# The tail of a chunk, 21 segments one per step, is laid out as eleven groups, most of two segments

**Profile.** One profiled execution on the slowest core, in us unless ns is written; L12 is line 12 of the kernel. 1 busy time (PEld: TensorE's weight loads), 2 busy tenths in 40 slices (PEclk: granted clock), 3 DMA queues, 4 the chain that ended last, 5 costly groups with the idle time before them and its releaser, 6 DMA issues.

```text
span 1695.1 us, 35991 instructions
## 1 busy us (share of the span) xinstructions
PE 1639.6 (97%) x13330; PEld 694.3 (41%) x13330; DVE 1356.4 (80%) x1388; ACT 1269.6 (75%) x2341; POOL 383.0 (23%) x494
## 2 busy tenths in 40 slices
PE   5999999999999999999999999999999999999997
PEld 3534333444434443344434444344434444344435
DVE  7778889887799878987799877988789877987504
ACT  6456778787688777887787777877777876877783
POOL 8344223123002320123101320023201230013200
PEclk9989999999999999999999999999999999999998
DMA  6621121101020010101001010201001010200000
GB/s 185 107 61 47 51 70 51 33 2 20 1 45 2 2 20 15 33 2 21 2 25 22 1 20 8 39 2 21 2 14 33 2 20 2 45 2 1 2 26 13
DMA packets 32587, 45.29 MB, mean 27 GB/s; under 512 B 4340, under 2 KB 19076, under 8 KB 32404
## 3 DMA queue, kind: packets, MB, share of 16 engines
q1 hardware_dynamic: 32416, 43.00, 11.2%
HBM read 27.68 MB, written 14.68 MB: 25 GB/s over the span
## 4 chain that ended last, share of the span: by engine, by line
PE 91%; ACT 3%; DVE 3%; issue 2%; POOL 0%; DMA 0%; ACTq 0%; DVEq 0%; POOLq 0%
PE bank L487 32%; PE bank L468 27%; PE wide L447 11%; PE bank L567 5%; PE bank L576 4%; ACT ring L1024 2%; PE bank L425 2%; PE bank L545 2%; DVE maxes L757 1%; PE bank L458 1%; PE bank L531 1%; PE bank L413 1%; PE bank L496 1%; PE wide L567 1%; PE bank L588 0%
## 5 line engine op out<-in xcount | busy, mean ns | idle before, releaser
L757 DVE TENSOR_REDUCE maxes<-wide 128x2 f32<-128x1024 f32 x1024 | 1236.0, 1224 | 220.0 <-PE wide L447 219.1
L1024 ACT ACTIVATE ring<-bank 128x512 f32<-128x512 f32 x2011 | 1087.8, 596 | 257.2 <-PE bank L468 173.5
L468 PE MATMUL bank<-queries,keys 50*128 50x512 f32 x2011 | 745.5, 448 | 12.0 <-ACT ring L1024 9.3
L447 PE MATMUL wide<-keys,queries 48*128 48x512 f32 x2048 | 745.0, 450 | 6.3 <-DVE maxes L757 6.1
L487 PE MATMUL bank<-ring,values 128*17 128x256 f32 (+1 forms) x7680 | 628.5, 399 | 3.5 <-ACT ring L1024 2.7
L468 PEld LDWEIGHTS bank<-queries,keys 50*128 50x128 f32 x2011 | 307.9, 185 | 471.3 <-ACT ring L1024 320.2
L447 PEld LDWEIGHTS wide<-keys,queries 48*128 48x128 f32 x2048 | 301.5, 185 | 25.7 <-issue 25.2
L487 PEld LDWEIGHTS bank<-ring,values 128*17 128x17 f32 x7680 | 127.2, 95 | 325.1 <-issue 235.3
L1307 POOL TENSOR_TENSOR relu<-relu 128x512 f32<-128x512 f32 x56 | 58.3, 1042 | 251.0 <-ACT relu L1079 250.7
L1229 POOL TENSOR_SCALAR mparts<-maxs 128x16 fp32r<-128x16 f32 x32 | 7.1, 221 | 475.9 <-DVE maxs L765 456.5
L1311 POOL TENSOR_TENSOR hidden<-relu,hidden 128x512 fp32r<-128x512 f32 x56 | 72.0, 1286 | 4.7
(11 more groups left out here) (143 smaller groups left out, 882.4 us busy)
## 6 DMA issues: line engine op xcount, KB each, us to landing
queries<-q_parts SPq DMA_DIRECT2D x96, 128.0 KB, 4.1
q_parts<-xT_lo SPq DMA_DIRECT2D x30, 256.0 KB, 2.0
x<-x SPq DMA_DIRECT2D x8, 512.0 KB, 6.2
out<-x SPq DMA_DIRECT2D x16, 256.0 KB, 2.2
keys<-k_parts SPq DMA_DIRECT2D x24, 128.0 KB, 4.7
ring<-x SPq DMA_DIRECT2D x2, 1024.0 KB, 6.1
x_slice<-x SPq DMA_DIRECT2D x2, 1024.0 KB, 10.2
queries<-mrows SPq DMA_DIRECT2D x128, 4.0 KB
```

Source lines behind the costliest of these rows:

```text
L447: ins = e.matmul(bank[:, half * BANK:(half + 1) * BANK], queries[rows, b % SLOTS, gp, q * P:(q + 1) * P], keys[rows, b % NG * GP + gp, at ...
L468: e.matmul(bank, keys[rows, b % NG * GP + g // 2, kt * P:(kt + 1) * P], queries[rows, b % SLOTS, g // 2, :]).then_inc(s_score, 1)
L757: e.tensor_reduce(maxes[:, b % 2, q, 2 * gp:2 * gp + 2, at], wide[n % 2][:, :].rearrange("p (j n) -> p j n", j=2), AX_X, ALU.max) \
L1024: e.activation(probs[n % RING], banks[USE["s", n][0]], ACT.Exp).then_inc(s_exp, 1)
```

**Starting point.**

| | before |
|---|---|
| time, median of 3 | 1699.02 us |
| the profiled execution's own time | 1697.24 us |
| its span in the trace | 1695.1 us |
| mean granted TensorE clock | 0.993 of full speed |
| TensorE matmul busy | 1639.6 us (97%) |
| VectorE busy | 1356.4 us (80%) |
| ScalarE busy | 1269.6 us (75%) |
| GpSimd busy | 383.0 us (23%) |
| maxima, VectorE (L757), 1024 times | 1224 ns each |
| exponentials, ScalarE (L1024), 2011 times | 596 ns each |
| square, round and subtract, GpSimd (L1307, L1309, L1311), 56 times each | 1042, 621 and 1286 ns |
| the chain that ended last | TensorE 91%, ScalarE 3%, VectorE 3% |

**Task.**

```python
def attn(x):                                     # 16 heads of 16
    q = x @ q_w.T + q_b
    xd = conv1d(x, conv_w, stride=2, pad=1, groups=C) + conv_b   # 2048 tokens
    k, v = xd @ k_w.T + k_b, xd @ v_w.T + v_b
    att = softmax(q_h @ k_h.T / sqrt(16))        # per head, 4096 x 2048
    return concat(att @ v_h) @ out_w.T + out_b

def ffn(x):                                      # hidden 1024, low rank 16
    h = bitlinear(x, w_fc) + gate * (x @ v.T @ fast_b.T @ u.T)
    return bitlinear(relu(h) ** 2, w_proj)

x = x + attn(layernorm(x))
return x + ffn(layernorm(x))
```

**Modification.** The tail's segments are laid out in eleven groups, of which one is empty, and each group runs in one step: two segments, or one half of the second product with all its 16 matmuls. A block has four such steps in place of six, so that the tail takes 11 of 16 places where it took 21 of 24. No bank is kept out of the ring within the loop any more. The relu has two buffers in turn, and the wait of a relu for GpSimd reaches back to the hidden tile before the last. To make room, the scaled low-rank product is written over its own input.

```diff
-        relu = sb("relu", [P, BANK])
+        relu = [sb("relu0", [P, BANK]), sb("relu1", [P, BANK])]
...
-        low = sb("low", [R, C])
+        low = vlr
...
-        TAIL_SEGS = 21
+        TAIL_GROUPS = ((0, 1), (2, 3), (), (5, 6), (7, 8), (9, 10), (11, 12), (13, 14), (15,), (16,), (17, 18))
...
-        STAGE_KT = (3, 5, 7, 9, 11, 15)
+        STAGE_KT = (3, 6, 9, 12)
...
-            if i in (15, 17):
-                return [("n", c, (i - 15) // 2)]
-            return [("back", c, i - 19)] if i >= 19 else []
-
-        def free_of(c, i):
-
-            return ("n", c, (i - 15) // 2) if c >= 0 and i in (16, 18) else None
+            if i in (15, 16):
+                return [("n", c, i - 15)]
+            return [("back", c, i - 17)] if i >= 17 else []
...
-        pending = [(-1, i) for i in range(WEIGHT_SEGS)]
+        pending = [[(-1, i)] for i in range(WEIGHT_SEGS)]
         for b in range(NB):
             for kt in (WEIGHT_KT if b < NG else STAGE_KT):
-                now = []
-                if kt == 3 and b >= NG and b % NG == 0:
-                    now, pending = pending, [(b // NG - 1, i) for i in range(TAIL_SEGS)]
-                segments[b, kt] = now + pending[:1]
+                if kt == STAGE_KT[0] and b >= NG and b % NG == 0:
+                    pending = [[(b // NG - 1, i) for i in group] for group in TAIL_GROUPS]
+                segments[b, kt] = pending[0] if pending else []
                 pending = pending[1:]
...
                     for key in (tail_uses(c, i) if c >= 0 else weight_uses(i)):
-                        table.lend(key, keep=key[0] == "n")
-                    if free_of(c, i):
-                        table.release(free_of(c, i))
+                        table.lend(key)
...
-                    narrow(c, (i - 15) // 2, range(FT // 2))
-                elif i in (16, 18):
-                    narrow(c, (i - 15) // 2, range(FT // 2, FT))
+                    narrow(c, i - 15, range(FT))
...
-                if n:
-                    e.wait_ge(s_hidden, 3 * n)
-                e.activation(relu[:, :], bank, ACT.Relu).then_inc(s_emptied[i], 1)
+                if n > 1:
+                    e.wait_ge(s_hidden, 3 * (n - 1))
+                e.activation(relu[f % 2][:, :], bank, ACT.Relu).then_inc(s_emptied[i], 1)
```

More of the change, by code:

```diff
@@ L602, in segment @@
                     widen(c, i - 7)
-                elif i in (15, 17):
-                    lend(("n", c, (i - 15) // 2))
+                elif i in (15, 16):
+                    lend(("n", c, i - 15))
                     if i == 15:
@@ L608, in segment @@
                             emptied(("w2t", KC - 1, 1))
-                    narrow(c, (i - 15) // 2, range(FT // 2))
-                elif i in (16, 18):
-                    narrow(c, (i - 15) // 2, range(FT // 2, FT))
-                elif i >= 19:
-                    turn_back(c, i - 19)
+                    narrow(c, i - 15, range(FT))
+                elif i >= 17:
+                    turn_back(c, i - 17)
             early = 0
@@ L849, in segment @@
                     project(c, i - 2)
-                elif i >= 19:
-                    add_rows(c, i - 19)
+                elif i >= 17:
+                    add_rows(c, i - 17)
             def normalise_late(h):
@@ L1109, in segment @@
                     widen(c, i - 7)
-                elif i in (16, 18):
-                    scale_result(c, (i - 15) // 2)
+                elif i in (15, 16):
+                    scale_result(c, i - 15)
             normalise_slice(0)
@@ L1317, in widen @@
                     e.wait_ge(s_filled[i], k + 1)
-                square(FT * c + f, ("h", c, f), relu[:, :], f)
+                square(FT * c + f, ("h", c, f), relu[f % 2][:, :], f)
             def segment(c, i):
@@ L1473, in segment @@
                     load_x1(c)
-                elif i >= 19:
-                    store(c, i - 19)
+                elif i >= 17:
+                    store(c, i - 17)
             load_slice(0)
```

**After the run.** Run time went down by 1.5%.

The changed kernel takes 1672.61 us (median of 4 runs, 1670.35 to 1679.33) against 1698.61 us of the kernel before on the same chip: ratio 0.9847, 95% interval 0.9813 to 0.9881, 26 us less.

The account below looks back on a forecast made before the run. The prediction took TensorE, 97% busy, to bound the loop: 1699 us less 15 for the kept bank, less 10 for joints, plus 3 for new waits, gave 1677 us, range 1661 to 1691.

Parts of the forecast that it names:

- the kept bank costs about 2.2 us a chunk: Score-bank ring: keeping no bank for the second product saves 1.82 us over a block's end plus about 0.4 within one.
- a joint costs 0.1 to 0.2 us: TensorE going into and out of tail segments: ten joints fall away per chunk, 7 to 14 us over seven chunks, taken as 10.
- The 3 us allowed for new waits: Added because a pair holds two of three ring banks and the second projected half is freed only after VectorE's statistics: 3 us.
- The strongest way to the other side: ScalarE and VectorE idle during pairs, then bind in the long segment-free stretch: 44 us added to 1674, 1718 us; slower given 0.05.
- Seven chunks: Multiplier for the kept bank's cost in the loop: about 2.2 us times 7 chunks, 15 us saved on TensorE's own path.

**Why the prediction was right.**

**The main cause.** The gain of 26 us comes for the larger part from the bank of PSUM (the memory that TensorE writes to) that each half of the second product kept out of the ring of score banks while it was split over two steps, and for the rest from fewer joints, the places where TensorE goes from the loop's matmuls to the tail's and back. With each half run whole in one step and everything else as before, the kernel took 1681.55 us against 1699.42 us in the same round (ratio 0.9892); with the pairs alone and the bank still kept, 1689.1 us (0.9943). A chunk's period, the time from one chunk's tail to the next chunk's, fell by 2.75 and by 1.24 us, by 4.21 us with both changes: the parts nearly add up. The 0.2 us that is left was not traced further; the new places of the groups in a block were not run alone, and no more than this is left for them.

**That the kept bank costs about 2.2 us a chunk** was right. The forecast had read 1.82 us for the half whose bank was kept over a block's end, from two like stretches of the trace before, 12.60 and 10.78 us long, and had put the other half's shorter stretch at about 0.4. Holding a bank out of the changed kernel's ring over the block's end alone, with no work for it, cost 2.14 us a chunk, somewhat more than 1.82, and brought back the same three waits of 0.45, 0.54 and 0.23 us for exponentials. The first two stand in the two steps where the multiplication with the values isn't divided in two: four score tiles come close together there, and with two banks the third tile waits for an exponential (596 ns each). The last stands where the block's sums are turned, which takes a bank of the ring too. With three banks these waits are gone: from 703 to 1271 us of the changed kernel's trace TensorE waits for nothing that the profile names. Of the 2.75 us that the whole halves gained 0.39 us are joints, by the lengths of the segments, so the kept bank accounts for 2.36 us by that run.

**That a joint costs 0.1 to 0.2 us** was right in size: ten joints a chunk were put at 10 us in all, and the traces have 0.22 to 0.24 us for each pair of hidden tiles, about 0.2 us for each half of the second product (4.13 to 3.92) and for the projections, 0.08 us for a pair of turns, 1.7 us a chunk or 12 us over seven. The Trainium skill, "TensorEngine Tiling (Array Packing)", section "Key Properties", says that switching between tiling modes drains TensorE; the tail's matmuls use the whole array and the loop's parts of it (128*128 against 50*128 and 128*17 in the timelines), and the joints in this trace agree with that, but no run here separates a drain from a weight load that comes late.

**The 3 us allowed for new waits** were not needed. A pair holds two of the three banks, which could have made score tiles wait, and yet from 703 to 1271 us no wait is named at any pair. A likely reason, which no run separates, is that the tail's own time in the pair (2.94 us for two hidden tiles) lets ScalarE work off what it owes before the next score tiles come. (The fall of the score tiles' waits from 9.3 to 0.2 us in the whole run doesn't show it: these waits had stood at block ends, where no segment runs any more.) It takes the second relu buffer: with one buffer the kernel took 1800.77 us, since the second relu of a pair then waits some 3 us for GpSimd.

**The strongest way to the other side**, put at 1718 us, was that ScalarE and VectorE, with almost no slack in a step, stand idle during a pair and then bind in the longer stretch without segments. It did not come about. In the changed kernel twenty half steps of such a stretch (849.34 to 873.60) take 1.213 us each, as long as the 1.21 to 1.23 us of those around the segments before; TensorE still sets the pace.

**Seven chunks was a little too many.** The forecast multiplied the kept bank's cost by seven. The last chunk inside the loop has its two-bank stretch in the last block, where the ring has seven banks, no maxima are left to make, and TensorE waits about 0.2 us in most steps for the exponentials. From the first turn of the seventh tail to that of the last, the gain was 1.50 us (178.99 to 177.49) and not 4.2. Six times 4.21 and 1.50 make 26.8 us; seven whole chunks would make 29.5. So the kept bank is worth about 14 us (six times 2.36) where the forecast had 15: a cost per chunk that was a little low and a chunk too many offset each other, which is luck. The forecast's 1677 us lies 4 us above the 1672.61 us measured, chiefly for the 3 us that were not needed and the 2 us more that the joints gave.

Busy time shows none of this: TensorE is busy for 97% of the span before and after, and for 97% with the halves whole. The Trainium skill, "Trainium Kernel Development and Optimization", section "Performance Expectations", calls matmul busy time a bad metric for how close a kernel is to its roofline (the best time that the chip allows), because matmuls are pipelined; the traces here agree, since the 97% stayed while 26 us went. The distance between starts of the same instructions told the difference.

**What to carry to other kernels.**

Where a ring of banks feeds a consumer that is nearly as slow as the producer, taking one bank away for some steps can cost a good part of the work that it holds (here 2.14 us over four steps, for a half of the product whose matmuls take 3.92 us): finish an accumulation in one step, even a long one, rather than keep its bank over several. Price a change in order by the distance between starts of the same instructions with and without the suspect, period by period, and add up the parts; then run each part alone. When like segments are put together, look at every hand-over buffer between them: with a single one here the gain of 26 us turned into a loss of about 101 us against the kernel before.

**What the hardware showed that was not expected.**

A short wait of TensorE can cost more than itself. In the changed kernel with one relu buffer in place of two, which took 1800.77 us, the matmuls after a wait of 1.47 us soon went at the lower of the two clock levels (1.2 in place of 2.4 GHz; the granted clock was 0.59 from 799 to 814 us): two of the widening matmuls started 0.86 us after the two before, where they start 0.46 us apart at the full clock. The timeline of TensorE in that run:

```profile
797.22 0.51 PE L461 MATMUL bank<-queries,keys 50*128 50x512 f32 x1 [1.47 <-ACT relu L1070]
...
807.99 1.05 PE L560 MATMUL bank<-xT_hi,w_lo 128*128 128x512 f32 x2
808.85 1.05 PE L560 MATMUL bank<-xT_lo,w_hi 128*128 128x512 f32 x2
...
814.46 0.49 PE L461 MATMUL bank<-queries,keys 50*128 50x512 f32 x1 [0.71 <-ACT relu L1070]
...
820.81 0.62 PE L560 MATMUL bank<-xT_hi,w_lo 128*128 128x512 f32 x2
821.27 0.62 PE L560 MATMUL bank<-xT_lo,w_hi 128*128 128x512 f32 x2
```

After the 0.71 us wait in the same chunk the full clock stayed (1.00 from 814 to 826 us). The granted clock of 796 to 850 us was 0.77, and about 14 of the 19.1 us that this chunk lost were clock, not waiting. That idleness lowers the clock and activity restores it is what the Trainium skill says ("TensorE: Matmul & The Clock Gate", "Part 1: The HAM clock gate"), and this trace agrees: the clock fell after the wait of 1.47 us and was full again after a stretch without one. In the changed kernel, where no such wait stands in the loop, the granted clock of a whole period was 1.00.
